# One image-convolution-and-attention kernel on eight cores: the order of VectorE's depthwise taps in the rows of q and k

## The edit

In rows 1 to 31 of stage 1 VectorE ran the seven taps with all three tiles in turn (k0, q0, k_rest, then the next tap). Now it runs seven taps of k0 and q0 in turn, and after them the seven taps of k_rest one after the other. Row 0, stage 2 and the other engines' programs are as before.

```diff
             for r in range(1, ROWS1):
-                for k in range(FIRST_ON_DVE, len(TAPS)):
-                    for m in DVE_TILES:
-                        tap(m, r, k)
+                for tiles in (DVE_TILES[:2], DVE_TILES[2:]):
+                    for k in range(FIRST_ON_DVE, len(TAPS)):
+                        for m in tiles:
+                            tap(m, r, k)
```

## The program it belongs to

```python
qkv = jnp.einsum('oc,bchw->bohw', qkv_w, _gn(x))
qkv = depthwise_3x3(qkv, dw_w)              # conv_general_dilated, 'SAME', one filter a channel
q, k, v = jnp.split(qkv, 3, axis=1)
q = q.reshape(b, HEADS, c, -1); k = ...; v = ...
q = _l2norm(q); k = _l2norm(k)
attn = softmax(einsum('bhcn,bhdn->bhcd', q, k) * temperature)
out = einsum('bhcd,bhdn->bhcn', attn, v).reshape(b, c, h, w)
return x + jnp.einsum('oc,bchw->bohw', proj_w, out)
```

## Baseline

| what | value |
| --- | --- |
| time, median of 2 runs | 1899.29 us (1885.57 to 1913.01) |
| the profiled execution | 1880.06 us, span 1878.3 us |
| spans of the eight cores | 1850.6 to 1878.3 us |
| VectorE busy | 1572.4 us (84%) |
| TensorE busy | 1418.9 us (76%) |
| ScalarE busy | 1070.1 us (57%) |
| L1029 (VectorE's taps), both groups | 1249.4 us in 782 and 121.1 us in 68 instructions |

### Profiler output for the unedited kernel

How to read it: one execution, slowest core, us unless ns; L and a number is a source line. 1 busy time by engine, 2 the same in 40 slices (tenths; PEclk the granted TensorE clock), 3 DMA queues, 4 the chain that set the end, 5 groups by cost and what they waited for, 6 DMA issues and landing times.

```text
span 1878.3 us, 16246 instructions; the slowest of 8 cores (1850.6 to 1878.3 us)
## 1 busy us (share of the span) xinstructions
PE 1418.9 (76%) x5602; PEld 701.4 (37%) x5602; DVE 1572.4 (84%) x1143; ACT 1070.1 (57%) x2313; POOL 123.5 (7%) x147
## 2 busy tenths in 40 slices
PE   0003778989888888889888988888846967868779
PEld 0001225445444444454544544543413322323233
DVE  5785588999999999999999999998789676957950
ACT  0001548687777777777867777776643534534422
POOL 0000100000000001000000000000000101000100
PEclk9999899999999999999999999999977978878878
DMA  9995654465446436447445544543498999997997
GB/s 306 339 340 177 149 137 102 94 152 138 107 103 151 102 95 153 100 98 171 114 96 138 142 96 110 152 101 101 146 218 236 254 265 289 281 285 206 296 249 172
DMA packets 85233, 326.99 MB, mean 174 GB/s; under 512 B 7936, under 2 KB 45376, under 8 KB 67232
## 3 DMA queue, kind: packets, MB, share of 16 engines
q1 hardware_dynamic: 48432, 196.71, 32.7%
q0 software_dynamic: 20592, 104.08, 28.4%
q10 hardware_dynamic: 16128, 25.17, 4.2%
HBM read 183.32 MB, written 62.14 MB: 131 GB/s over the span
## 4 chain that ended last, share of the span: by engine, by line
PE 31%; DMA 28%; ACT 20%; DVE 14%; issue 6%; ACTq 0%; SPq 0%; DVEq 0%; POOLq 0%
DVE conv_mem L1029 11%; PE psum L480 9%; DMA result<-second_mem 8%; PE psum L503 7%; DMA u_mem<-x_img 6%; DMA a_rows<-conv_mem 5%; PE psum L485 5%; ACT second_mem L755 5%; ACT u_mem L680 4%; PE psum L589 4%; ACT ao_main L724 4%; DMA v_rows<-conv_mem 3%; PE psum L533 3%; DMA u_mem<-v_rows 3%; ACT qk_mem L703 2%
## 5 line engine op out<-in xcount | busy, mean ns | idle before, releaser
L1029 DVE SCALAR_TENSOR_TENSOR conv_mem<-u_mem,taps,conv_mem 128x1024 f32<-128x1024 f32 (+1 forms) x782 | 1249.4, 1671 | 68.2 <-ACT u_mem L680 60.3
L480 PE MATMUL psum<-x_ring,w_main 128*128 128x512 f32 (+1 forms) x1104 | 432.6, 640 | 178.0 <-ACT u_mem L680 165.3
L680 ACT ACTIVATE u_mem<-psum,u_bias 128x512 f32<-128x512 f32 x382 | 241.1, 685 | 299.1 <-PE psum L485 247.1
L480 PEld LDWEIGHTS psum<-x_ring,w_main 128*128 128x128 f32 (+1 forms) x1104 | 136.8, 170 | 366.1 <-issue 186.8
L485 PE MATMUL psum<-x_ring,w_rest 64*128 64x512 f32 (+1 forms) x1104 | 239.7, 644 | 0.0
L533 PE MATMUL psum<-qk_mem 128*96 128x192 f32 x1024 | 196.9, 357 | 23.4 <-ACT qk_mem L703 23.4
L503 PE MATMUL psum<-u_mem,pair_diag 128*128 128x512 f32 x384 | 186.5, 639 | 35.2 <-ACT qk_mem L703 35.2
L533 PEld LDWEIGHTS psum<-qk_mem 128*96 128x96 f32 x1024 | 181.3, 180 | 45.5 <-ACT qk_mem L703 27.2
L755 ACT ACTIVATE second_mem<-u_mem,taps 128x1024 f32<-128x1024 f32 (+1 forms) x114 | 168.3, 1505 | 35.6 <-DMA result<-second_mem 35.6
L724 ACT ACTIVATE ao_main<-conv_mem 128x256 f32<-128x256 f32 x448 | 181.4, 426 | 0.2
L1029 DVE SCALAR_TENSOR_TENSOR conv_mem<-u_mem,taps,result 128x2048 f32<-128x2048 f32 x68 | 121.1, 1812 | 62.2 <-DMA result<-second_mem 41.1
(11 more groups left out here) (101 smaller groups left out, 834.8 us busy)
## 6 DMA issues: line engine op xcount, KB each, us to landing
x_ring<-x_k SPq DMA_DIRECT2D x34, 1536.0 KB, 9.3
u_mem<-x_img SPq DMA_DIRECT2D x23, 2048.0 KB, 19.9
result<-second_mem POOLq DMA_DIRECT2D x34, 1024.0 KB, 7.9
x_ring<-x_v SPq DMA_DIRECT2D x18, 1536.0 KB, 14.0
result<-second_mem POOLq DMA_DIRECT2D x34, 512.0 KB, 4.7
logits_mem<-second_mem POOLq DMA_DIRECT2D x32, 512.0 KB, 6.6
v_rows<-conv_mem SPq DMA_DIRECT2D x16, 1024.0 KB, 16.5
qk_mem<-second_mem POOLq DMA_DIRECT2D x14, 1024.0 KB, 12.2
```

Of the source, the lines that this page charges most:

```text
L480: pe.matmul(to, w_main[:, col:col + width], x_ring[:, x_set % 2, s:s + 3:2, :], start=True, stop=False)
L680: ins = act.activation(rows, bank, ACT.Identity, bias=u_bias[:, i:i + 1])
L1029: dve.scalar_tensor_tensor(acc, u[m][:, (g + dy) % 4, :, dx:dx + W], taps[:, i, k:k + 1], before, ALU.mult, ALU.add).then_inc(taps_done[m], 1)
```

## A guess before measuring

The prediction took a VectorE-ScalarE loop to bound stage 1's rows: about 19 + 22.0 + 1.3 us, likeliest 42.7 against 34.0, about 8.7 us more in some 30 rows, 260 us. It forecast 2150 us, 2085 to 2225.

## Timing with the edit

Run time went up by 15.4%.

The kernel takes 2169.76 us (median of 11 runs, 2157.98 to 2183.51) against 1889.43 us before (median of 10 runs beside them). The ratio is 1.1536, with a 95% interval from 1.1485 to 1.1587: slower by 15%. Times here are medians of all runs, while ratios and intervals compare only runs in which neither die was held back by a lower granted clock, so the two can differ a little.

A forecast was written before the change was run, and what follows sets the result against it.

The forecast's parts named there:

- The length of the loop: Stage 1 rows: the VectorE-ScalarE loop takes 42 to 45 us a row, likeliest 42.7, against 34.0 before.
- the three terms: Stage 1 row loop: about 19 us on ScalarE, 22.0 us on VectorE, 1.3 us for k_rest's own tap.
- VectorE's share: Stage 1 row, q0's first tap up to k_rest's: 6 x 3.47 + 1.2 = 22.0 us, plus k_rest's tap 1.3 us.
- The mis-sized term: ScalarE's k_rest tap to the end of q0's squares: 21.6 us, about 19 without the wait for TensorE.
- a wait of 2.50 us for TensorE: In ScalarE's way through the loop: left out, since TensorE could have its banks ready; 21.6 us becomes about 19.
- where the prediction said: Stage 1 rows: VectorE stands idle at each row's start, ScalarE and TensorE in the middle.
- a fixed price of the order: Five-pair run's rival, VectorE's serial k_rest taps or bunching: at most a fifth of the loss goes, over 2100 us.
- a threshold that is crossed: Five-pair run's other case, k_rest late or not late: the time would stay near 2170 us.
- The smaller cost: VectorE's k_rest taps following a same-tile tap: 0.13 us each, 0.8 us a row, falling into idle time.
- The way to the other side: Loop stays under VectorE's own row, its 38.0 us wait for squares goes, near 1865 us; chance of faster 0.03.

## Afterwards

### Why the prediction was right

**The cause: a loop between two engines through one buffer.** The changed kernel is slower by 15% because k_rest's first VectorE tap came some 21 us later in the row (six pairs of k0 and q0 taps at 3.47 us), and ScalarE may overwrite k_rest's only first-tap buffer only once that tap is done. ScalarE's program is in order, so the second taps and the squares behind it stood still too, and VectorE needs those squares to begin the next row. With a second buffer for that one tap, and VectorE's order left as changed, the kernel took 1884.79 us, 0.9984 of the time before (0.9950 to 1.0017). With that one VectorE tap put back to third place and the other six left last, it took 1898.42 us, 1.0035 of it.

**The length of the loop.** The prediction added about 19 us on ScalarE (from its k_rest tap to the end of q0's squares), 22.0 us on VectorE (from q0's first tap up to k_rest's) and 1.3 us for that tap. It gave 42 to 45 us a row with 42.7 likeliest, 0.4 us more than the three terms add up to, and forecast 2150 us. The rows took 43.88 us, and the kernel 2169.76 us. VectorE's share was right: 23.2 us in each of 26 rows. The mis-sized term is ScalarE's: 19.5 to 21.1 us, 20.4 on average. The prediction had struck out a wait of 2.50 us for TensorE, on the ground that TensorE could have its results ready. The first result was ready, but ScalarE waited for the next, 0.65 to 2.3 us a row, and its share moves with this wait: without it the share is 18.3 us in every second row and 18.8 us in the rest. The matmuls that it waits for began at half the clock, as the rows at the end show. There four of them took 3.78 us where four such took 1.96 us at the full clock; the 1.82 us between would cover the wait of 1.54 us in that row (an estimate from these rows). VectorE and ScalarE stood idle for each other where the prediction said, 10.4 and 12.9 us a row.

**The size follows the place of the tap.** When k_rest's first tap came behind five pairs of k0 and q0 taps in place of seven, the row fell to 37.21 us and the time to 1962.21 us. Two pairs take 2 x 3.47 = 6.94 us in the kernel before, and the row fell by 6.67. The loss is neither a fixed price of the order nor a threshold that is crossed.

**The smaller cost.** The prediction put 0.13 us on each k_rest tap that must wait for the tap right before it, and said that it would fall into idle time. With a second buffer for k_rest's first tap, where VectorE is full in the shortest rows, these are 33.33 us against 32.58 in the kernel before: 0.75 us for six such taps, 0.125 us each. In the kernel after the change these taps run behind the one that closes the loop, and VectorE idles some 10 us a row, so the cost falls into idle time as was said.

**The way to the other side.** The prediction named a faster outcome, 1865 us, if the loop stayed under VectorE's own row, since k_rest's late tap would no longer wait for its own squares. With the loop removed by the second buffer, VectorE's wait for squares did fall to 23.1 us in some 29 rows, from 38.0, but the time was that of the kernel before within the interval (0.9950 to 1.0017). The 15 us gained there stand against about 22 us for the k_rest taps run one behind the other (0.75 us in 29 rows, an estimate from the shortest rows). So even with the loop gone, no gain of that size came of the new order.

**ScalarE's order is part of it.** With ScalarE's two k_rest taps put behind the squares of k0 and q0, the time was 1945.79 us; 224 of the 281 us of loss went. What is left goes with a wait that this edit made, 174 us of ScalarE in 1000 us, 28.7 before, for the DMAs that free the second taps' shared buffer. That this wait alone makes up the rest isn't shown.

**The gap at the start of the row.** The gap repeated at the start of every row, 8 to 10 us on VectorE, the engine that had been the fullest (84% of the span before). The Trainium skill, "Perfetto Trace Analysis", section "Optimization Strategy", says that the same gap repeating on the engine that should be full can mean too little room for the next tile, as by the number of buffers. The traces agree: one more buffer of 4 KB a partition, with nothing of either engine's order changed, took 12.9 us of waiting a row out of ScalarE and 9.6 us out of VectorE (10.4 to 0.8).

### What to carry to other kernels

Before a consumer's instruction is moved later, list what its completion frees. If the producer of the next round is waiting for that one instruction, and what the consumer needs to begin the next round stands behind the producer in its own queue, the two form a loop: add the way from the consumer's start to that instruction and the way from there back to the consumer's start, and compare the sum with the row (here 23.2 + 20.4 us against 34.05). Either free the buffer early (do the one releasing instruction first and leave the rest late) or give it a second copy; moving the producer in its queue can put the wait on the next shared buffer.

### What the runs showed of the hardware

A stall elsewhere made TensorE slow for a while after it. From the windows view of the changed kernel (from:to, length, then busy us and instructions of TensorE, its weight loads, VectorE, ScalarE and GpSimd, the granted TensorE clock, DMA share, GB/s):

```profile
928.30:932.00 3.70, 3.70 (x4) 1.18 (x4) 3.59 (x4) 3.57 (x5) 0.62 (x1) 0.50 0.00 0
934.20:937.20 3.00, 3.00 (x11) 1.00 (x10) 0.15 (x1) 1.46 (x3) 0.00 (x0) 1.00 1.05 197
```

After 5.80 us of idle time TensorE's next four matmuls ran at a granted clock of 0.50, the 1.2 GHz level, and took 3.78 us; the next group of four, of the same shape, began at 934.18 at a clock of 1.00, the 2.4 GHz level, and took 1.96 us. Over 600 to 1200 us the granted clock was 0.85 after and 0.95 before. The Trainium skill, "TensorE: Matmul & The Clock Gate", section "Part 1: The HAM clock gate (the "warmup" mystery)", says that the gated clock is the default and that activity releases it; the trace agrees in these two rows. The lower clock came with the stall and isn't its cause, though it lengthens the loop by the waits told above: with the second buffer for k_rest's first tap, and no other change, the granted clock was 0.92 in that stretch and the time that of the kernel before.
